# Constant TensorE products behind each group's products in both conversions of a graph kernel

## The edit

Behind the rank products of every group, and behind its node products, TensorE runs six products of a constant 128x128 bf16 matrix with 256 bf16 columns (the fp32 identity read as bf16). They write bank 0 of MP, wait for nothing, signal nothing, and nobody reads what they write.

```diff
+            def keep_running(L, g, k):
+
+
+                for _ in range(6):
+                    t.matmul(MPb[0][:, 0:2 * P], identb[:, :], ident[:, :].bitcast(BF16), start=True, stop=True)
+
+            def ranks_to_nodes(L):
+                in_turn(t, ((rank_rows, 0), (keep_running, 0), (node_rows, 1), (keep_running, 1)), L)
+
+            ranks_to_nodes(0)
-            in_turn(t, ((rank_rows, 0), (node_rows, 1)), 0)
...
-            in_turn(t, ((rank_rows, 0), (node_rows, 1)), 1)
+            ranks_to_nodes(1)
```

## The computation

```python
def gat(h, fc_w, attn_w, src, dst):
    z = h @ fc_w.T
    e = leaky_relu((z @ attn_w[0, :64])[src] + (z @ attn_w[0, 64:])[dst], 0.01)
    w = exp(e - segment_max(e, dst)[dst])
    alpha = w / segment_sum(w, dst)[dst]
    return segment_sum(alpha[:, None] * z[src], dst)

def gnn(x, src, dst, edge_attr, msg_w, msg_b, self_w, self_b):
    messages = concatenate([x[src], edge_attr], axis=1) @ msg_w + msg_b
    agg = segment_sum(messages, dst) / maximum(degree(dst), 1.0)[:, None]
    return x @ self_w + self_b + agg

x = layernorm(x + gat(x, L0_gnn_fc_w, L0_gnn_attn_w, src, dst))
x = layernorm(x + gnn(x, src, dst, edge_attr_32, L1_gnn_msg_w, L1_gnn_msg_b, L1_gnn_self_w, L1_gnn_self_b))
```

## Where the time went without the edit

| | |
|---|---|
| median of 3 runs | 6664.16 us |
| the profiled execution's own time | 6672.78 us |
| its span | 6669.6 us |
| mean granted TensorE clock | 0.831 of full speed |
| busy: PE, DVE, ACT, POOL | 69%, 63%, 60%, 72% |
| rank products (L1470) | x392 over both conversions, first start 4230.2 us |
| node products (L1477) | x392 over both conversions, last start 6659.2 us |

### One profiled run, no edit

The page is one execution under the profiler, slowest core; times in us unless marked ns, Lnnn a source line. Parts: engine busy times, 40 slices in busy tenths (PEclk is TensorE's granted clock), DMA queues, the critical chain, the costliest instruction groups (busy, mean ns, idle before and its releaser), DMA issues.

```text
span 6669.6 us, 179384 instructions
## 1 busy us (share of the span) xinstructions
PE 4624.0 (69%) x37698; PEld 3684.0 (55%) x37699; DVE 4169.7 (63%) x17839; ACT 3982.5 (60%) x9925; POOL 4768.8 (72%) x4793
## 2 busy tenths in 40 slices
PE   2555665665566565556556667779898989898997
PEld 1444554544445444445444455756666667666667
DVE  4745555554555555455555566677777777777776
ACT  0555665665566566556656666567666666666672
POOL 6577777777777777777777776177777767777772
PEclk9877777787778787777878777699999999999996
DMA  2222222222222222222222222211111111111111
GB/s 68 44 39 39 40 41 41 40 41 39 39 41 41 40 41 40 39 40 41 41 40 41 40 41 37 46 26 27 29 27 27 27 27 27 27 26 28 26 27 29
DMA packets 664699, 243.07 MB, mean 36 GB/s; under 512 B 572106, under 2 KB 587764, under 8 KB 664002
## 3 DMA queue, kind: packets, MB, share of 16 engines
q0 software_dynamic: 152112, 158.10, 12.4%
q1 hardware_dynamic: 511989, 78.71, 6.7%
HBM read 221.91 MB, written 14.53 MB: 35 GB/s over the span
## 4 chain that ended last, share of the span: by engine, by line
issue 31%; PE 28%; DVE 16%; ACT 12%; ACTq 7%; DVEq 5%; POOL 1%; another core or an unknown queue 1%; SPq 0%; DMA 0%; POOLq 0%
PE MP L1318 6%; DVE acc L1184 5%; ACT rank_rows_t L1601 5%; PE MP L1511 3%; ACT L L1612 3%; PE MP L1500 3%; DVE rank_rows_t L1206 3%; DVEq L1172 3%; PE EDP L1397 3%; ACTq L1612 3%; PE EDP L1494 2%; ACTq L1582 2%; PE MP L1316 2%; PE HB L1494 1%; ACT acc L1593 1%
## 5 line engine op out<-in xcount | busy, mean ns | idle before, releaser
L629 POOL DMA_INDIRECT arena<-in_x_dram,idxg x3125 | 3073.4, 983 | 1021.2 <-issue 969.0
L681 POOL DMA_INDIRECT arena<-x_by_node,pair x1589 | 1616.4, 1017 | 596.7 <-issue 476.9
L943 DVE SCALAR_TENSOR_TENSOR L<-iota,loT,EDP 128x128 f32<-128x128 f32 x3136 | 958.7, 342 | 710.2 <-PE EDP L1397 704.4
L1316 PE MATMUL MP<-zrow 1*99 1x512 bf16 x782 | 348.2, 445 | 1303.0 <-DVE U L966 841.9
L1500 PE MATMUL MP<-arena 128*128 128x192 bf16 x9457 | 1205.6, 248 | 0.3 <-ACT arena L1697 0.3
L1592 ACT ACTIVATE acc<-MP 99x511 f32 x782 | 466.6, 597 | 1185.1 <-PE MP L1318 1040.7
L1318 PE MATMUL MP<-U,L 128*99 128x128 f32 x6256 | 1040.1, 318 | 0.0
L1697 ACT ACTIVATE arena<-EDP 128x392 bf16<-128x392 f32 x1536 | 765.3, 499 | 380.8 <-PE EDP L1494 363.9
L1318 PEld LDWEIGHTS MP<-U,L 128*99 128x99 f32 x6256 | 850.5, 193 | 205.5 <-issue 205.5
L1500 PEld LDWEIGHTS MP<-arena 128*128 128x128 bf16 x9457 | 868.1, 99 | 167.4 <-issue 8.6
L1697 ACT ACTIVATE arena<-HB 128x392 bf16<-128x392 f32 x1536 | 742.1, 497 | 314.4 <-PE HB L1494 303.4
(11 more groups left out here) (285 smaller groups left out, 5872.7 us busy)
## 6 DMA issues: line engine op xcount, KB each, us to landing
arena<-in_x_dram,idxg POOLq DMA_INDIRECT x3125
L<-in_edge_attr_dram SPq DMA_DIRECT2D x781, 64.0 KB
arena<-x_by_node,pair POOLq DMA_INDIRECT x1589, 2.5
tile_lists<-lsb SPq DMA_DIRECT2D x25, 128.0 KB, 2.5
acc<-in_x_dram SPq DMA_DIRECT2D x1, 3104.0 KB
pair<-tile_lists SPq DMA_DIRECT2D x96, 32.0 KB
arena<-in_x_dram SPq DMA_DIRECT2D x13, 224.0 KB
x_by_node<-arena SPq DMA_DIRECT2D x13, 224.0 KB
```

What stands on the lines that cost most here:

```text
L629: g.indirect_dma_start(Gt[:, half * BT + k * GT + j, :], None, x[:, :], bass.IndirectOffsetOnAxis(ap=idxg[:, half, k * GT + j:k * GT + j + ...
L681: g.indirect_dma_start(ring[:, s % 2 * GT + j, :], None, x1_dram[:, :], bass.IndirectOffsetOnAxis(ap=lst_idx[:, s, 2 * GT + j:2 * GT + j + ...
L943: return v.scalar_tensor_tensor(out=selj[:, j, :], in0=iota[:, :], scalar=loT[:, bass.ds(q0 + j, 1)], in1=EDb[sl][:, j, :], op0=ALU.is_equ ...
```

## Measured

Change in run time: +0.69%.

The changed kernel takes 6705.67 us (median of 6 runs, 6703.05 to 6711.16), against 6661.12 us for the kernel before (6 runs beside it, 6651.89 to 6667.22). The ratio is 1.0069, 95% interval 1.0059 to 1.0079: slower by 44.5 us.

The account below looks back on a forecast made before the run. TensorE was taken to bound both conversions, and VectorE the second once the clock rose. Gains of 14 x 0.8 plus 14 x 0.7, 21 us, less some 5 us for cold first groups, gave 16 us: 6648 us, range 6634 to 6728.

Parts of the forecast that it names:

- TensorE sets the pace in both conversions: Both conversions: TensorE is the limit, busy 39.79 of 40 us in the second and 35.06 in the first.
- A product of 256 columns takes 107 ns at full clock and 213 ns at half: Added products, both conversions: twelve in each of 28 groups cost 1.3 us a group at full clock or 2.6 at half.
- The unbroken columns lift the clock: Both conversions: the added columns raise the granted clock from 0.50, halving a group's own products to about 3.0 us; likeliest, by little.
- At full clock VectorE sets the pace, at about 5.2 us a group: Second conversion: TensorE needs 4.3 us a group, VectorE 4.7 us and some gaps, say 5.2 us.
- 14 x 0.8: Second conversion: gain of 0.8 us in each of 14 groups if the clock rises.
- half of 5 us: Cold first groups: some 5 us taken off the gain of both conversions together.
- 0.7 us a group: First conversion: about 0.7 us won in each of 14 groups if the clock rises.
- The way to the other side: Both conversions: clock stays at 0.50, additions cost 36 us in the second and 26 in the first, 6726 us; slower 0.38.

## Review

### Why the prediction was wrong

**The cause of the outcome.** The changed kernel is 44.5 us slower because twelve constant products a group, six behind the rank products and six behind the node products (each of these a block), run at 1.2 GHz on an engine that already set the pace there. In the trace after, six products take 1.28 us, TensorE is busy 40.00 of 40 us in both conversions at a granted clock of 0.50, and a group of the second conversion takes 8.32 us where it took 6.03. The two conversions grew by 20.6 and 29.7 us. With the products cut from 256 to 32 columns, in the same places, 13 of the 44.5 us were left, so the columns make the cost and not the step in the program.

**"TensorE sets the pace in both conversions": right in the second, and for most of the first.** VectorE's wait for TensorE ahead of its residual add grew from 3.5 to 22.3 us in ten groups of the second conversion, with its own work unchanged. In the first conversion TensorE had waited for ScalarE's copies of the windows: 8.1 us in nine waits inside the conversion before, none after. Part of the addition went into that time: this conversion grew by 20.6 us and the second by 29.7, and the 8.1 us are most of the difference.

**"A product of 256 columns takes 107 ns at full clock and 213 ns at half": right, to 2 ns.** It took 213 ns in the changed kernel, and 109 ns at full clock: 46 in a row took 5.02 us, from 6591.79 to 6596.81 us in the trace of a kernel with 40 more such products behind the first group's rank products and again behind its node products. The Trainium skill ("TensorE: Matmul & The Clock Gate", "Wait — 56ns, not 53.3ns?") gives the columns over 1.2 GHz when cold, and the columns over 2.4 GHz and about 2.5 ns more when warm. By that 256 columns are an estimated 213 and 109 ns, and the trace agrees with both.

**"The unbroken columns lift the clock": the step that failed.** The forecast had the granted clock at 1.00 and a group's own products at half their time; it stayed at 0.50 in both conversions. This step carried the whole forecast of 6648 us. The evidence for it was one window behind the first conversion in which other, wider products ran at 1.00; that stage puts 192 and 392 columns behind every weight load, one after the other. Nothing in the trace spoke for 1.28 us of constant products between 2.88 us of narrow fp32 products. In the runs, six products in each of the two places of a group left the clock at 0.50 (6705.67 us), with the identity and with varied numbers alike; twelve in one place lifted it for part of the time (6683.29 us); ten in each place also for part (6682.59 us); sixteen in each place held it at 1.00 in both conversions behind the first group (6670.59 us, one run). Why six are too few is not settled by them.

The Trainium skill ("TensorE: Matmul & The Clock Gate", Part 1: The HAM clock gate) says that "the default state is throttled, and activity releases the throttle", and its table calls the level of 1.2 GHz "Idle/cold" and that of 2.4 GHz "Busy/warm". The trace agrees on the two levels (a granted clock of 0.50 and 1.00). It does not agree that busy is warm: a TensorE which the profile calls busy all the time, for 115 us in each conversion, stayed at 0.50, and there the measurement decides.

**"At full clock VectorE sets the pace, at about 5.2 us a group": right in kind, too low for a long stretch.** In that kernel with 40 more products in two places of the first group, the later blocks had six, and the groups behind started 4.33, 5.06, 4.94 and 5.89 us apart at a clock of 1.00. With ten products a block the second conversion of the traced execution held 1.00 to its end: TensorE without waits took 5.2 us a group (from 6599.90 to 6605.10 us), and seven groups behind these took 5.70 us each, with VectorE busy 8.70 of 10 us and TensorE at times waiting for ScalarE's copies, which stand in ScalarE's program behind work that waits for VectorE. That conversion took 79.1 us against 85.4, a gain of 6.3 us where the forecast had 14 x 0.8, 11 us, less about half of 5 us. So the gain exists where the clock is up, and it is smaller than forecast. For the first conversion the forecast had 0.7 us a group, 10 us, without a row for it; the one trace that held full clock there, with sixteen products a block, took 94.0 us against 94.6.

**The clock that does not hold: a term that the prediction did not have.** A TensorE at twice the clock has more time than work and waits. With six products a block, the clock had fallen to 0.50 behind a wait of 1.29 us and stayed there for the rest of the conversion; with ten, the first conversion of the same execution fell back for most of its length and took 115.4 us against 94.6, and the median of the runs is 14 us above the kernel before (6682.59 against 6668.42). Sixteen products a block fill the time up, at 6.51 us a group, which is no less than the 6.03 us at half clock without them. No count of products that was tried beat the kernel before on the median.

**The way to the other side, 6726 us because the clock stays down: right in kind, and its 62 us more are 17.5 too many.** It charged 2.6 us a group in the second conversion, 36 us, where 8.32 less 6.03 makes 2.29 and the conversion grew by 29.7 us: a block of fp32 products before a bf16 one takes 2.88 us from start to start in place of 2.99. In the first it charged 26 us, where 20.6 were measured. The conversions grew by 50.3 us in the two traces and the medians are 44.5 us apart; the 6 us between lie within the scatter of the runs, and were not traced further. The range, up to 6728 us, held this case; the chance of 0.38 for slower was too low against 0.46 for a lift that no row had shown.

### What to carry to other kernels

Work that is added to lift TensorE's clock is paid at once, at half clock, wherever TensorE sets the pace; the lift has to be seen in the granted clock of that very stretch before it is counted. Try one kernel with far more of it than needed (sixteen for six here): it tells in one run whether the clock can rise there, and what a group then costs. It does not bound what a smaller count can do: the second conversion took 92.2 us with sixteen and 79.1 us with ten, in one execution of each. And ask which engine is next: if it is close (5.7 of 6.0 us a group here), the faster TensorE will wait, and may lose the clock again.

### What the runs showed of the hardware

- A TensorE with no idle time in the profile ran 115 us at a granted clock of 0.50 in each conversion, on fp32 products of 64 to 66 columns with stretches of bf16 products of 1.28 us between them; with sixteen products a block in place of six it went to 1.00 and held.
- Twelve products in one place lifted the clock in part of the time, six in each of two places never did, at the same number of columns a group.
- With six products a block and the clock up, waits of TensorE of 0.34 and 0.56 us left it at 1.00, and behind waits of 0.92 us (first conversion) and 1.29 us (second) it fell. With twelve in one place a wait of 1.46 us left it up, and one of 1.29 us, a group later, and one of 0.44 us in the first conversion did not: the length of one wait alone does not tell.
- Products of 256 columns whose operands are mostly zeros lifted the clock as well; where the count was too small, varied numbers did not help (0.50 with both).
- A bf16 product of 32 columns with its own weights took 35 ns at half clock (six in 0.21 us, 6604.94 to 6605.15), where 32 columns at 1.2 GHz are an estimated 27 ns.
